# Sorted feed-forward: a tile's results are scattered one tile later, from three output buffers

## The diff under test

`y` has three buffers and three semaphores where it had two. In GpSimd's step `i` the tile scattered is `i - 2`, not `i - 1`, and there is one step more at the end. Row numbers have four buffers as before, and the buffer of tile `j` is free when the scatter of tile `j - 4` is complete; that wait, ScalarE's wait for a free `y` and the wait at the end now count three semaphores.

```diff
-        y = [m.sb(f"y{i}", [P, 2, E]) for i in range(2)]
+        y = [m.sb(f"y{i}", [P, 2, E]) for i in range(3)]
...
-        y_out = [m.sem.from_zero(f"y_out{i}") for i in range(2)]
+        y_out = [m.sem.from_zero(f"y_out{i}") for i in range(3)]
...
-                for i in range(2):
-                    sp.wait_ge(y_out[i], 32 * ((NT + 1 - i) // 2))
+                for i in range(3):
+                    sp.wait_ge(y_out[i], 32 * len(range(i, NT, 3)))
...
-                            y[j % 2][:, a, :], None).then_inc(y_out[j % 2], 16)
+                            y[j % 3][:, a, :], None).then_inc(y_out[j % 3], 16)
...
                     if j >= 4:
 
-                        pool.wait_ge(y_out[j % 2], 32 * ((j - 4) // 2 + 1))
+                        pool.wait_ge(y_out[(j - 4) % 3], 32 * ((j - 4) // 3 + 1))
...
-                for i in range(NT + 1):
+                for i in range(NT + 2):
                     if i + 1 < NT:
                         keep_ids(i + 1)
                     if i + 2 < NT:
 
                         pool.wait_ge(wl_rdy, 2 * (i + 2) + ONE)
                         fetch(i + 2)
-                    if i:
-                        pool.wait_ge(y_rdy, i + ONE)
-                        pool.wait_ge(ids_set, 2 + i + ONE)
-                        give(i - 1)
+                    if i > 1:
+                        pool.wait_ge(y_rdy, i - 1 + ONE)
+                        pool.wait_ge(ids_set, 2 + i - 1 + ONE)
+                        give(i - 2)
...
-                    if j >= 2:
-                        act.wait_ge(y_out[j % 2], 32 * (j // 2))
-                    nc.scalar.activation(y[j % 2][:], out[j % 2][:], ACT.Copy).then_inc(y_rdy, 1)
+                    if j >= 3:
+                        act.wait_ge(y_out[j % 3], 32 * (j // 3))
+                    nc.scalar.activation(y[j % 3][:], out[j % 2][:], ACT.Copy).then_inc(y_rdy, 1)
```

## What the kernel has to compute

```python
shared_out = (silu(x @ sg.T) * (x @ su.T)) @ sd.T
topk_w, topk_idx = top_k(softmax(x @ router_w.T), 2)      # weights are then normalised
combine[token, topk_idx] += topk_w
eout = einsum(silu(x @ eg[e].T) * (x @ eu[e].T), ed[e])   # for each expert e
out = shared_out + sum over e of eout * combine
x = layernorm(x + out)
```

## Where the time went without the edit

| | |
|---|---|
| median of 3 runs | 4724.78 us (4724.17 to 4729.09) |
| the profiled execution | 4731.27 us, its span 4729.5 us |
| TensorE busy over the span | 3961.9 us (84%) |
| 4350 to 4450 us: TensorE, VectorE, ScalarE, GpSimd busy | 87.05, 62.31, 55.95, 51.84 us |
| granted TensorE clock in that stretch | 0.95 |
| DMA in that stretch | share 0.57, 199 GB/s |
| scatter of results, issue to landing, median from 4240 to 4660 us | 3.6 us |
| load of gate and up weights, issue to landing, median there | 5.7 us |

### Its profile

How to read it: one execution, slowest core, us unless ns; L and a number is a source line. 1 busy time by engine, 2 the same in 40 slices (tenths; PEclk the granted TensorE clock), 3 DMA queues, 4 the chain that set the end, 5 groups by cost and what they waited for, 6 DMA issues and landing times. The chain is left out here.

```text
span 4729.5 us, 91394 instructions
## 1 busy us (share of the span) xinstructions
PE 3961.9 (84%) x30051; PEld 2398.6 (51%) x30396; DVE 2993.8 (63%) x5440; ACT 2183.9 (46%) x3141; POOL 614.3 (13%) x423
## 2 busy tenths in 40 slices
PE   7299999999999999999996639986978996499883
PEld 4144444444444444444443238865754443389883
DVE  6378787787877778787784444453335556356665
ACT  7056665666656666566563022222223322235553
POOL 0411111101111101101110000000000000235551
PEclk9589999999999999999997759998989997699996
DMA  6311111111111111110112411100000000325554
GB/s 220 106 27 24 29 35 24 36 33 24 29 35 24 35 33 24 29 35 24 33 34 55 113 43 34 27 0 18 0 20 0 0 0 1 133 102 198 196 197 151
DMA packets 151095, 257.91 MB, mean 55 GB/s; under 512 B 35449, under 2 KB 109273, under 8 KB 144345
## 3 DMA queue, kind: packets, MB, share of 16 engines
q1 hardware_dynamic: 132589, 172.11, 12.9%
q0 software_dynamic: 18048, 80.00, 4.7%
HBM read 196.51 MB, written 68.36 MB: 56 GB/s over the span
## 5 line engine op out<-in xcount | busy, mean ns | idle before, releaser
L799 DVE TENSOR_TENSOR att_kmax<-att_kmax,again 128x512 f32<-128x512 f32 x1980 | 1324.0, 682 | 203.9 <-PE again L486 187.5
L682 ACT ACTIVATE att_prob<-score 128x1024 f32<-128x1024 f32 x1024 | 1042.3, 1022 | 625.2 <-DVE score L848 376.1
L486 PE MATMUL again<-att_q,att_k 96*128 96x512 bf16 (+3 forms) x2508 | 840.7, 362 | 99.9 <-DVE att_kmax L799 57.2
L561 PE MATMUL oacc<-att_prob,att_v 128*32 128x256 f32 (+1 forms) x8704 | 663.8, 382 | 0.0
L486 PE MATMUL score<-att_q,att_k 128*128 128x512 bf16 (+3 forms) x2089 | 551.3, 347 | 47.7 <-issue 38.2
L486 PEld LDWEIGHTS again<-att_q,att_k 96*128 96x128 bf16 x2508 | 216.8, 97 | 711.3 <-DVE att_kmax L799 472.7
L781 DVE TENSOR_TENSOR again<-again,att_band 128x147 f32<-128x147 f32 (+2 forms) x726 | 260.4, 359 | 218.8 <-PE again L486 216.8
L561 PEld LDWEIGHTS oacc<-att_prob,att_v 128*32 128x32 f32 x8704 | 216.5, 108 | 343.9 <-issue 309.0
L736 POOL PARTITION_ALL_REDUCE att_allmax<-att_kmax x66 | 213.4, 3234 | 1363.0 <-DVE att_kmax L799 1357.2
L500 PE MATMUL item_acc<-att_pwin,att_vtab 128*16 128x32 f32 x5644 | 366.0, 237 | 8.7 <-ACT att_rel L628 5.5
L500 PEld LDWEIGHTS item_acc<-att_pwin,att_vtab 128*16 128x16 f32 x5644 | 330.0, 113 | 54.3 <-issue 35.3
(11 more groups left out here) (265 smaller groups left out, 6670.7 us busy)
## 6 DMA issues: line engine op xcount, KB each, us to landing
att_qband<-q_parts SPq DMA_DIRECT2D x216, 64.0 KB, 2.2
att_q<-q_parts SPq DMA_DIRECT2D x216, 64.0 KB, 2.2
att_k<-k_late SPq DMA_DIRECT2D x216, 64.0 KB, 2.2
att_k<-k_early SPq DMA_DIRECT2D x216, 64.0 KB, 2.2
slots<-in_blank SPq DMA_DIRECT2D x1, 10023.0 KB, 34.0
moe_xg<-slots SPq DMA_DIRECT2D x39, 257.0 KB, 3.7
ffn_wb<-router_rows SPq DMA_DIRECT2D x64, 128.0 KB, 3.3
fin_r<-results SPq DMA_DIRECT2D x16, 512.0 KB, 5.9
```

The source lines that it names most:

```text
L486: mm = nc.tensor.matmul(out[:, c - a:d - a], k[early][u][0:rows, kt * P:(kt + 1) * P], q[u][0:rows, c:d], start=True, stop=True)
L561: mm = nc.tensor.matmul(oacc[g * VC:(g + 1) * VC, a - g * QG:b - g * QG], v[u % 2][:, early, kt * VC:(kt + 1) * VC], prob[f % NPROB][:, a: ...
L682: nc.scalar.activation(prob[f % NPROB][:], score[f % 2][:], ACT.Exp, scale=0.25).then_inc(exp_done, 1)
L799: nc.vector.tensor_tensor(here, here, again[c][:], ALU.max).then_inc(again_read, 1)
```

## On the chip

Run time stayed within half a per cent, up by 0.3%.

| | before | changed |
|---|---|---|
| median, 20 runs each | 4728.49 us (4720.0 to 4735.9) | 4742.24 us (4731.82 to 4756.04) |
| span of the profiled execution | 4729.5 us | 4740.0 us |
| first to last copy of a tile's results (38 steps) | 4259.2 to 4652.9, 393.7 us | 4248.7 to 4663.3, 414.6 us |

The ratio is 1.003, 95% interval 1.0022 to 1.0038: slower by 13.75 us. In the two traces the expert tiles lost 414.6 - 393.7 = 20.9 us, a step growing from 10.36 to 10.91 us. The spans differ by less: in the changed kernel's profiled execution the first copy of results came 10.5 us earlier, 8.0 us of it from the attention, which the change does not touch (it ended at 2526.1 against 2534.1 us). One execution of each kernel was profiled, so how much of this is chance is not shown.

The account below looks back on a forecast made before the run. TensorE, held up by late weight loads, was taken to set the expert tiles' pace. A step of 9.8 us in place of 10.6 us saves 38 x 0.8 = 30 us, giving 4695 us, range 4677 to 4724.

Parts of the forecast that it names:

- What bounds the tiles: Expert tiles: TensorE sets the pace but idles 41 us ahead of gate products, GpSimd issuing weight loads some 4.5 us late.
- The gain of a scatter one tile later: Expert tiles: weights land before ScalarE asks, most of TensorE's 41 us goes; a step without them takes 9.5 us.
- The wait given in return: GpSimd, before keeping row numbers: waits for a scatter just issued; cycle 8.9 to 10.9 us, taken as 9.8 us.
- The strongest way to the other side: Tiles: new wait last in every tile, weights and scatters in one queue; cycle 11.1 us, 4744 us; slower chance 0.09.

## Afterwards

### Why the prediction was wrong

The prediction was 4695 us, 30 us faster; measured were 4742.24 against 4728.49 us, 14 us slower.

**What bounds the tiles: right.** Weights that come late hold TensorE up, and they come late because GpSimd issues their load late. With the load no longer held up (six buffers for row numbers in place of four), ScalarE's wait for weights (39.5 us before, 81.6 us in the changed kernel) is gone and the kernel takes 4678 us.

**The gain of a scatter one tile later: right in kind, too small.** The prediction counted only TensorE's 41 us of idle time, for a step of 9.5 us at best. It also put the old step at 10.6 us, from gate product to gate product, which takes in the filling of the first tile; between the copies of results it is 10.36 us. With the landing wait out of the way (six row-number buffers, the rest as changed) the step is 340.5 / 38 = 8.96 us. Over the tiles, in the kernel before, in the changed one, and in the changed one with six buffers (us, busy of TensorE and its weight loads, VectorE, ScalarE, GpSimd, granted clock, DMA share, GB/s):

```profile
4259.20:4652.90 393.70, 353.98 (x2824) 349.60 (x2822) 246.07 (x257) 224.45 (x295) 216.90 (x182) 0.96 0.53 188
```
```profile
4248.70:4663.30 414.60, 358.80 (x2824) 352.38 (x2822) 245.14 (x257) 222.13 (x295) 246.36 (x181) 0.95 0.52 179
```
```profile
4253.30:4593.80 340.50, 340.00 (x2823) 336.53 (x2822) 245.17 (x257) 222.21 (x295) 224.71 (x181) 1.00 0.61 217
```

The same products keep TensorE busy for 353.98, 358.80 and 340.00 us. Beside the idle time, 393.70 - 353.98 = 39.7 us before, the products took 14 us longer, at a mean granted clock of 0.96 in place of 1.00, a term that the prediction left out.

**The wait given in return: named, but its cycle was summed without the copy. This is the step that failed.** The prediction saw that GpSimd, before it keeps the next row numbers, would wait for a scatter just issued. It made GpSimd's cycle, from one weight load to the next, from two loads (2.6 us), two scatters (2.7 to 4.7 us) and a landing (3.6 us), 8.9 to 10.9 us, and took 9.8. In the changed kernel the mean of 34 cycles was 11.41 us. Those three terms were about right: in the tile from 4338.67 to 4350.53 us the loads and scatters take 6.1 us with the gaps between them, and the wait for landing after the second scatter averages 119.6 / 35 = 3.4 us. For the landing that is partly luck: the 3.6 us of the table count from the start of a scatter's issue, so they overlap the writing of its descriptors, and counted like that the landing took 4.9 us in the changed kernel.

Left out was what stands between the wait and the load: the copy of the row numbers, at 0.2 us in most tiles of the kernel before, but 1.7 us at the median and up to 2.3 us here. In 34 of the 35 tiles that waited for a landing, the copy began while VectorE was in its 2.29 us subtraction of 128 x 2048 numbers, and it ended within 0.1 us of that subtraction's end; in the tile above, copy and subtraction start at 4348.14 and 4348.04 and end at 4350.38 and 4350.33 us. Why the two meet in nearly every tile was not tested.

What the copies were worth shows in GpSimd's sums over the 38 steps. First the copies of row numbers, then the scatters, each before and changed (stretch, its length, us busy with these and their count, granted clock, DMA share, GB/s):

```profile
4259.20:4652.90 393.70, 11.08 (x36) 0.96 0.53 188
```
```profile
4248.70:4663.30 414.60, 59.23 (x35) 0.95 0.52 179
```
```profile
4259.20:4652.90 393.70, 127.86 (x76) 0.96 0.53 188
```
```profile
4248.70:4663.30 414.60, 104.66 (x76) 0.95 0.52 179
```

GpSimd's idle time fell from 393.70 - 216.90 = 176.8 us to 414.60 - 246.36 = 168.2 us, since 119.6 us of waits for landings replaced nearly all of the 154.3 us of waits for results. The scatters took 23 us less. The copies took 48 us more, over twice the 20.9 us that the tiles lost. Had they stayed as short as before, with the rest of the cycle as it was, the tiles would have been some 27 us faster than before, close to the 30 us that were forecast; this is an estimate from these sums, and no run shows it.

**The strongest way to the other side** was put at a cycle of 11.1 us and 4744 us. In numbers that is what happened: 0.5 us more a step were put there and 0.55 measured, and the time was met to 2 us. The agreement is partly luck. It put the long cycle down to weights and scatters in one queue, but the wait for landing, 3.4 us, was within the sum, and the slow copy made the cycle long; with queue and order kept and two more buffers for row numbers the kernel took 4677.9 us. The way to a slower kernel deserved far more than a chance of 0.09, since the sum's own upper end already lay above the old step.

**The main cause of the outcome**: GpSimd works in program order, the row numbers wait there for the scatter of four tiles back, and moving the scatter by a tile made that the scatter issued last, so that the next weight load waited for its landing and for the copy behind it: 119.6 us of waits for landings and 59.2 us of copies in the tiles, where the kernel before had none and 11.1 us. That the wait's place ahead of the load is the cause is shown three ways: with six row-number buffers, so that the wait is for an older scatter, the kernel took 4677.9 us, 64 us under the changed kernel's median; with the load moved ahead of that wait and nothing else, 4674.2 us; and with such a wait put into the kernel before, 4755.3 against 4730.1 us. The third output buffer alone took 4733.5 us, no difference from before. How the 64 us divide between the landing and the slow copy was not run by itself. The two runs that take the wait away take the slow copy away too, and the run that adds the wait to the kernel before has slow copies as well (1.8 us at the median); only the sums of GpSimd's time above measure their shares.

### What to carry to other kernels

When work is moved later on an engine that works in order, ask of every wait on that work how many steps it then lies back: with a ring of four buffers, a wait for the transfer issued last but one became a wait for the transfer issued last. Make the ring deeper, by as many steps as the work was moved or more (here two more buffers were tried, not one), or put what the other engines are waiting for ahead of the wait. A cycle on such an engine has to be summed with everything in it, small copies too, and set against the old step; a sum whose upper end lies above the old step gives no leave to forecast a gain.

### What was not expected of the hardware

**A copy of 256 numbers held for 2.2 us.** On GpSimd it took 185 to 210 ns in all 39 tiles with the load moved ahead, where it never met the large subtraction, and up to 2311 ns in the changed kernel. In another tile of the changed kernel, the two timelines:

```profile
4438.80 2.29 DVE L2165 TENSOR_TENSOR moe_wl<-moe_raw,moe_wh 128x2048 fp32r<-128x2048 f32 x1 [4.55 <-ACT moe_wh L2082]
```
```profile
4438.85 2.28 POOL L1931 COPY moe_ids<-moe_xg 128x2 uint32<-128x2 uint32 x1 [3.76 <-DMA results<-moe_y,moe_ids]
```

It starts 0.05 us after the subtraction and ends 0.04 us after it. With six row-number buffers it met a smaller subtraction, of 128 x 512 numbers and 0.69 us, in 35 tiles, and took 0.59 us at the median. The Trainium skill, "SBUF — State Buffer", section "Who interferes with whom", says that a VectorE instruction with two SBUF inputs contends with a GpSimd instruction that reads SBUF; the trace agrees, with both inputs of the subtraction in SBUF and 2.28 us in place of 0.2 us. Descriptors of a transfer took longer beside that subtraction too: with six row-number buffers those of the down weights took 2.62 us in the tile where they ran from 4375.20 to 4377.82 us and the subtraction from 4374.69 to 4376.98, against 0.96 us in most tiles of the kernel before. There it cost nothing, since the load had time to spare.

**The clock after a stall.** In stretches of 4 us of the changed kernel (columns as in the sums over the tiles above):

```profile
4438.00:4442.00 4.00, 3.31 (x29) 3.10 (x27) 2.89 (x2) 1.52 (x3) 2.99 (x2) 1.00 0.01 2
4442.00:4446.00 4.00, 1.63 (x12) 1.66 (x13) 3.26 (x5) 3.38 (x6) 3.09 (x4) 0.93 0.94 305
4446.00:4450.00 4.00, 4.00 (x24) 4.00 (x24) 0.93 (x2) 2.33 (x2) 1.40 (x1) 0.64 0.64 223
4450.00:4454.00 4.00, 4.00 (x36) 4.00 (x35) 3.30 (x4) 1.53 (x4) 2.87 (x3) 1.00 0.13 30
```

TensorE, at 1.00 (2.4 GHz) before, sat idle for more than half of the second stretch; in the third it never stopped, at a mean of 0.64, between the levels of 1.2 and 2.4 GHz, and got through 24 products where the fourth, at 1.00, held 36. This stall was so paid for twice: in idle time, and in slower products after it.
